# A two-layer graph kernel: short attribute pieces cut by partitions, softmax steps reordered, most node columns folded and normed ahead of the last chunk

**Profile.** How to read it: one execution, slowest core, us unless ns; L and a number is a source line. 1 busy time by engine, 2 the same in 40 slices (tenths; PEclk the granted TensorE clock), 3 DMA queues, 4 the chain that set the end, 5 groups by cost and what they waited for, 6 DMA issues and landing times.

```text
span 903.8 us, 27636 instructions
## 1 busy us (share of the span) xinstructions
PE 740.8 (82%) x9597; PEld 648.0 (72%) x9597; DVE 735.3 (81%) x1419; ACT 441.5 (49%) x1490; POOL 398.1 (44%) x380
## 2 busy tenths in 40 slices
PE   2457677677786037999999999999999999999964
PEld 2344445444432037999999999999999999999954
DVE  3898989999768819888898898898898899899711
ACT  2265666766622201355555455555555555555550
POOL 1300000000000177777767776777777777777000
PEclk9599999999988569999999999999999999999985
DMA  4000000000034211121111121121121121121000
GB/s 95 15 1 1 1 2 1 1 1 1 15 134 149 57 24 19 36 53 31 35 47 31 34 50 31 30 53 30 32 52 31 33 51 31 31 53 31 6 2 10
DMA packets 91981, 30.23 MB, mean 33 GB/s; under 512 B 77428, under 2 KB 86221, under 8 KB 91928
## 3 DMA queue, kind: packets, MB, share of 16 engines
q1 hardware_dynamic: 77744, 25.79, 11.0%
q0 software_dynamic: 11904, 3.26, 3.2%
q10 hardware_dynamic: 2280, 0.52, 0.3%
HBM read 28.76 MB, written 0.75 MB: 33 GB/s over the span
## 4 chain that ended last, share of the span: by engine, by line
PE 65%; DVE 20%; issue 5%; DMA 4%; ACT 2%; ACTq 1%; POOL 1%; DVEq 0%; SPq 0%; POOLq 0%
PE ps L1692 30%; PE ps L1712 22%; DVE window L1044 9%; PE ps L1526 4%; PE ps L1722 4%; DVE window L1050 4%; DMA window<-in_edge_attr 2%; PE ps L1555 2%; POOL arena L627 1%; DVE window L1080 1%; DMA arena<-x_tab,src_row 1%; DVE window L1083 1%; PE ps L1758 1%; ACT arena L852 0%; DVE window L1059 0%
## 5 line engine op out<-in xcount | busy, mean ns | idle before, releaser
L627 POOL DMA_INDIRECT arena<-x_tab,src_row x372 | 388.0, 1043 | 417.2 <-DMA x_tab<-arena 281.0
L1692 PE MATMUL ps<-arena 128*128 128x119 bf16 x5208 | 322.9, 218 | 26.9 <-DVE arena L1375 17.8
L1692 PEld LDWEIGHTS ps<-arena 128*128 128x128 bf16 x5208 | 306.3, 99 | 35.7 <-DVE arena L1375 18.3
L1712 PE MATMUL ps<-arena 128*90 128x128 f32 (+1 forms) x1612 | 239.3, 291 | 0.0
L834 ACT COPY arena<-ps 90x384 f32<-90x384 f32 (+1 forms) x217 | 98.2, 453 | 218.4 <-PE ps L1712 209.8
L1712 PEld LDWEIGHTS ps<-arena 128*90 128x90 f32 x1612 | 191.6, 159 | 7.6 <-issue 7.6
L1526 PE MATMUL ps<-window 128*128 128x300 bf16 (+2 forms) x812 | 116.4, 288 | 61.3 <-DVE window L1050 61.1
L728 ACT CAST arena<-ps 128x500 f32 x203 | 121.5, 598 | 78.0 <-PE ps L1529 58.3
L1403 DVE TENSOR_TENSOR arena<-arena,ps 128x768 f32<-128x768 f32 (+1 forms) x124 | 136.7, 1122 | 1.1
L1044 DVE TENSOR_TENSOR window<-iota_hi,doubled 128x800 bf16<-128x800 f16 (+1 forms) x232 | 131.9, 632 | 0.3 <-PE ps L1529 0.3
L1526 PEld LDWEIGHTS ps<-window 128*128 128x128 bf16 x812 | 64.9, 101 | 92.2 <-DVE window L1050 71.7
(11 more groups left out here) (180 smaller groups left out, 402.3 us busy)
## 6 DMA issues: line engine op xcount, KB each, us to landing
arena<-rem_tab SPq DMA_DIRECT2D x31, 448.0 KB
arena<-b_tab SPq DMA_DIRECT2D x403, 6.0 KB
window<-in_edge_attr SPq DMA_DIRECT2D x12, 512.0 KB, 4.2
arena<-x_tab,src_row POOLq DMA_INDIRECT x372
arena<-in_dst SPq DMA_DIRECT2D x1, 384.0 KB
arena<-in_src SPq DMA_DIRECT2D x1, 384.0 KB
arena<-in_edge_type SPq DMA_DIRECT2D x1, 384.0 KB
arena<-const_check ACTq DMA_DIRECT2D x1, 320.0 KB, 4.1
```

The costliest lines, as they stand in the source:

```text
L627: pool.indirect_dma_start(x_rows[:, k, j, :], None, x2_tab, bass.IndirectOffsetOnAxis(ap=src_row[:, t:t + 1], axis=0),).then_inc(s_r3[k], 16)
L1692: last = mm(PS[b][:, q * FX * HC:(q + 1) * FX * HC], src_oh[:, k, i // 3, t * P:(t + 1) * P], x2_parts[:, i // 3, i % 3].rearrange("p f h ...
L1712: last = mm(PS[FILL_BANK[i]][0:RELS, at + d0 * F:at + d1 * F], type_f[:, k, G * j + q, :], outer[q][:, k, j, :], start=(q == 0), stop=(q = ...
```

**Old kernel.**

| | before |
|---|---|
| median of 3 runs | 906.38 us |
| the profiled execution | 905.66 us, span 903.8 us |
| TensorE, VectorE, ScalarE, GpSimd busy | 740.8, 735.3, 441.5, 398.1 us |
| granted TensorE clock, mean of the span | 0.935 |
| granted clock, 370 to 860 us / 880 to 904 us | 1.00 / 0.50 |
| chain that ended last: PE, DVE, issue, DMA | 65%, 20%, 5%, 4% |
| attribute DMA from issue to landing, min / median / max | 3.7 / 4.2 / 10.3 us |
| TensorE idle ahead of the transposes behind the last attribute piece (L1653) | 8.7 us |

**Computes.**

```python
def _gin_conv(x, src, dst, eps, wa, ba, wb, bb, n_nodes):
    agg = jax.ops.segment_sum(x[src], dst, num_segments=n_nodes)
    h = (1.0 + eps) * x + agg
    return jax.nn.relu(h @ wa + ba) @ wb + bb

def _L0_gnn_ref(...):
    h = jax.nn.relu(_gin_conv(x, src, dst, eps1, w1a, b1a, w1b, b1b, n))
    h = _gin_conv(h, src, dst, eps2, w2a, b2a, w2b, b2b, n)
    return jax.nn.log_softmax(h, axis=1)

def _L1_gnn_ref(...):
    W_rel = jnp.matmul(w_comp, V).reshape(num_rels, in_dim, out_dim)
    h_src = h[src]
    z_src, z_dst, z_e = h_src @ Ws.T, h[dst] @ Ws.T, he @ Ws.T
    e = jnp.concatenate([z_src, z_e, z_dst], axis=1) @ Wa.T
    msg = jnp.einsum('ei,eio->eo', h_src, W_rel[rel_type]) * e
    return jax.ops.segment_sum(msg, dst, num_segments=n_nodes)

x = _layernorm(x + _L0_gnn_ref(x, ...))
x = _layernorm(x + _L1_gnn_ref(x, edge_attr_16, ...))
```

**Change tried.** An attribute piece with fewer than 128 partitions is loaded as two DMAs, 32 and 5 partitions, beside the rest row's. On ScalarE, Exp and Ln stand ahead of the two logit copies. On VectorE, x is added to the shifted logits, and two buffers are cleared, before the wait for Exp. The sync engine loads the first source digits once the second layer's dense products are done, and the relation weights behind them. The destination product of the node logits is made behind the source sum. Gather tables are made for all four chunks of nodes in one operation each, four operations in place of sixteen. Twenty of the 25 columns are folded into a bank of their own, normed and stored ahead of the last chunk's sum, the other five at the end.

```diff
+EARLY = DENSE[4][1]                     # 20 columns
+EARLY_CHUNKS = -(-GA * (AFTER[4] + 1) // (CW * G))
...
# sync engine
-            sp.wait_ge(s_sm, 1)
-            sp.dma_start(w_out[:, :, 0:F], w_tab.rearrange("(r i) o -> r i o", i=F)).then_inc(s_wr, 16)
...
             with sp.If(even > 0):
+                sp.wait_ge(s_den, 2 * ND)
                 spread_digits(0, 0)
                 spread_digits(1, 1)
+                load_weights()
                 sp.wait_ge(s_ab, 1)
...
-            sp.dma_start(out[0:top, :].rearrange("(c p) f -> p c f", p=P), tA[:, 0:NC - 1, :]).then_inc(s_out, 16)
+            sp.dma_start(out[0:EARLY * P, :].rearrange("(c p) f -> p c f", p=P), tA[:, 0:EARLY, :]).then_inc(s_out, 16)
+            sp.wait_ge(s_res, 2)
+            sp.dma_start(out[EARLY * P:top, :].rearrange("(c p) f -> p c f", p=P), tA[:, EARLY:NC - 1, :]).then_inc(s_out, 16)
...
# ScalarE
-            act.wait_ge(s_lT, 1)
-            nc.scalar.copy(logit[:, 0:512], PS[0][:, :]).then_inc(s_logit, 1)
-            nc.scalar.copy(logit[:, 512:], PS[1][:, 0:EDGE_COLS - 512]).then_inc(s_logit, 1)
             act.wait_ge(s_sm, 1)
             nc.scalar.activation(tB, tA, ACT.Exp).then_inc(s_exp, 1)
             act.wait_ge(s_sum, 1)
             nc.scalar.activation(st2[:, :], st1[:, :], ACT.Ln).then_inc(s_ln, 1)
+            act.wait_ge(s_lT, 1)
+            nc.scalar.copy(logit[:, 0:512], PS[0][:, :]).then_inc(s_logit, 1)
+            nc.scalar.copy(logit[:, 512:], PS[1][:, 0:EDGE_COLS - 512]).then_inc(s_logit, 1)
...
                 chunk_copies(WCHUNKS, 1, staged=False, typed=False)
+                root_of_early()
                 chunk_copies(WCHUNKS + 1, 0, staged=False, typed=False, filled=False)
...
# VectorE
+            x2N = x2_c[:, 0:NC, 0:F]
+            x_and_z = x2_rest[:, 0:NC, 0:F]
+            dve.wait_ge(s_sm, 1)
+            v.tensor_tensor(x_and_z, tA, xN[:, :, :], ALU.add).then_inc(s_xz, 1)
+            v.memset(w_out[:, :, F:], 0.0)
+            v.memset(x2_c[:, NC:, :], 0.0)
             dve.wait_ge(s_exp, 1)
             v.tensor_reduce(st1[:, :], tB, AX.X, ALU.add).then_inc(s_sum, 1)
+            dve.wait_ge(s_xz, 1)
             dve.wait_ge(s_ln, 1)
-            chain(v.tensor_tensor(tA, tA, row(st2), ALU.subtract))
-            chain(v.tensor_tensor(tA, tA, xN[:, :, :], ALU.add))
-            x2N = x2_c[:, 0:NC, 0:F]
-            v.memset(w_out[:, :, F:], 0.0)
-            v.memset(x2_c[:, NC:, :], 0.0)
+            chain(v.tensor_tensor(tA, x_and_z, row(st2), ALU.subtract))
             layer_norm(x2N, tA, 1).then_inc(s_x2, 1)
...
-                v.tensor_tensor(tB, x2N, u_rows[:, 2:3, :].broadcast_to([P, NC, F]), ALU.mult).then_inc(s_parts, 1)
                 dve.wait_ge(s_parts, 1)
                 v.tensor_reduce(x2_c[:, 0:NC, F], x2_rest[:, 0:NC, 0:F], AX.X, ALU.add).then_inc(s_ab, 1)
+                v.tensor_tensor(tB, x2N, u_rows[:, 2:3, :].broadcast_to([P, NC, F]), ALU.mult).then_inc(s_parts, 1)
...
-                for k in range(KC):
-                    last = v.tensor_copy(tables(0, k), chunks(x2_c, k))
-                last.then_inc(s_parts, 1)
+                v.tensor_copy(tables(0), chunks(x2_c)).then_inc(s_parts, 1)
...
-            dve.wait_ge(s_sT, 1)
-            chain(v.tensor_tensor(tA, by_node, x2N, ALU.add))
-            layer_norm(tA, tA, 2).then_inc(s_res, 1)
+            for h, (a, b) in enumerate(((0, EARLY), (EARLY, NC))):
+                dve.wait_ge(s_sT, h + 1)
+                chain(v.tensor_tensor(tA[:, a:b, :], by_node[h], x2N[:, a:b, :], ALU.add))
+                layer_norm(tA[:, a:b, :], tA[:, a:b, :], 2 + h, a, b).then_inc(s_res, 1)
...
# TensorE
+                def fold_nodes(h, c0, c1):
+
+                    for c in range(c0, c1):
+                        w = min(P, NODES - c * P)
+                        last = mm(PS[h][0:w, (c - c0) * F:(c - c0 + 1) * F], sums[:, c * P:c * P + w], fold_cols[:, :],
+                                  start=True, stop=True)
+                    last.then_inc(s_sT, 1)
+
+                pe.wait_ge(s_mask, WCHUNKS * QW)
+                pe.wait_ge(s_c3, EARLY_CHUNKS * CW + 1)
+                fold_nodes(0, 0, EARLY)
                 gather_and_sum(WCHUNKS, 1, here=False, ahead=False)
                 sum_chunk(WCHUNKS - 1, 0)
                 pe.wait_ge(s_c3, WINDOWS + 1)
-                for c in range(NC):
-                    w = min(P, NODES - c * P)
-                    last = mm(PS[0][0:w, c * F:(c + 1) * F], sums[:, c * P:c * P + w], fold_cols[:, :], start=True, stop=True)
-                last.then_inc(s_sT, 1)
+                fold_nodes(1, EARLY, NC)
...
# attribute pieces
-    yield (attr[top:top + tiles * P, :].rearrange("(t e) f -> t (e f)", e=P)[
-        :, q * ATTR_E * F:(q + 1) * ATTR_E * F], sb[0:tiles, :])
+    for t0, t1 in ((0, tiles),) if tiles == P else ((0, tiles // 16 * 16), (tiles // 16 * 16, tiles)):
+        yield (attr[top + t0 * P:top + t1 * P, :].rearrange("(t e) f -> t (e f)", e=P)[
+            :, q * ATTR_E * F:(q + 1) * ATTR_E * F], sb[t0:t1, :])
```

More of the change, by code:

```diff
@@ L81 @@
 AFTER = tuple(min(GROUPS - 1, -(-b * P * 13 // 200) + 4) if b < NC else GROUPS - 1 for _, b in DENSE)
+EARLY = DENSE[4][1]
+EARLY_CHUNKS = -(-GA * (AFTER[4] + 1) // (CW * G))
+assert EARLY_CHUNKS < WCHUNKS - 1
 assert TILES_A >= TILES and ACHUNKS % 2 == 1 and WA * NC <= 512
@@ L357, in build_gnn @@
         s_exp = sem("exp_done")
+        s_xz = sem("x_added")
         s_sum = sem("exp_sum")
@@ L507, in _, with load_weights @@
             load_attr(range(RING, ATTR_N))
-            sp.wait_ge(s_sm, 1)
-            sp.dma_start(w_out[:, :, 0:F], w_tab.rearrange("(r i) o -> r i o", i=F)).then_inc(s_wr, 16)
+            def load_weights():
+                sp.dma_start(w_out[:, :, 0:F], w_tab.rearrange("(r i) o -> r i o", i=F)).then_inc(s_wr, 16)
             def spread_digits(n, k):
@@ L548, in _ @@
             with sp.Else():
+                sp.wait_ge(s_sm, 1)
+                load_weights()
                 sp.wait_ge(s_split_t, 4)
@@ L572, in _ @@
             top = (NC - 1) * P
-            sp.dma_start(out[0:top, :].rearrange("(c p) f -> p c f", p=P), tA[:, 0:NC - 1, :]).then_inc(s_out, 16)
+            sp.dma_start(out[0:EARLY * P, :].rearrange("(c p) f -> p c f", p=P), tA[:, 0:EARLY, :]).then_inc(s_out, 16)
+            sp.wait_ge(s_res, 2)
+            sp.dma_start(out[EARLY * P:top, :].rearrange("(c p) f -> p c f", p=P), tA[:, EARLY:NC - 1, :]).then_inc(s_out, 16)
             sp.dma_start(out[top:NODES, :], tA[0:NODES - top, NC - 1, :]).then_inc(s_out, 16)
-            sp.wait_ge(s_out, 32)
+            sp.wait_ge(s_out, 48)
         @block.gpsimd
@@ L852, in copy_sum, with root_of_early @@
                 nc.scalar.copy(sums[:, bass.ds(at + 1, W - 1)], o[:, 1:W]).then_inc(s_c3, 1)
+            def root_of_early():
+                act.wait_ge(s_var, 2)
+                nc.scalar.activation(st2[:, 0:EARLY], st1[:, 0:EARLY], ACT.Sqrt).then_inc(s_sqrt, 1)
             def chunk_copies(n, k, staged=True, typed=True, filled=True, summed=True):
@@ L884, in _ @@
                 stages(2, src_row)
+                root_of_early()
             act.end_ifs()
-            act.wait_ge(s_var, 2)
-            nc.scalar.activation(st2[:, :], st1[:, :], ACT.Sqrt).then_inc(s_sqrt, 1)
+            act.wait_ge(s_var, 3)
+            nc.scalar.activation(st2[:, EARLY:], st1[:, EARLY:], ACT.Sqrt).then_inc(s_sqrt, 1)
         @block.vector
@@ L1172, in gin, with layer_norm @@
                 linear(2 * r + 1)
[L1174 to L1180, removed]
+            def layer_norm(o, i, k, c0=0, c1=NC):
+                each = lambda t: t[:, c0:c1].rearrange("p (c a) -> p c a", a=1).broadcast_to([P, c1 - c0, F])
+                square, s1, s2 = tB[:, c0:c1, :], st1[:, c0:c1], st2[:, c0:c1]
+                chain(v.tensor_reduce(s1, i, AX.X, ALU.add))
+                chain(v.tensor_scalar(s1, s1, 1.0 / F, None, ALU.mult))
+                chain(v.tensor_tensor(i, i, each(st1), ALU.subtract))
+                chain(v.tensor_tensor(square, i, i, ALU.mult))
+                chain(v.tensor_reduce(s1, square, AX.X, ALU.add))
+                v.tensor_scalar(s1, s1, 1.0 / F, EPS, ALU.mult, ALU.add).then_inc(s_var, 1)
                 dve.wait_ge(s_sqrt, k)
-                chain(v.reciprocal(st2[:, :], st2[:, :]))
-                return v.tensor_tensor(o, i, row(st2), ALU.mult)
+                chain(v.reciprocal(s2, s2))
+                return v.tensor_tensor(o, i, each(st2), ALU.mult)
             even = sorted_flag(dve)
@@ L1318, in gather_tables @@
             def gather_tables():
-                chunks = lambda t, k: t.rearrange("p (h k) f -> p k h f", k=KC)[:, k]
-                tables = lambda s, k: x2_parts[:, k, s].rearrange("p f h -> p h f")
+                chunks = lambda t: t.rearrange("p (h k) f -> p k h f", k=KC)
+                tables = lambda s: x2_parts[:, :, s].rearrange("p k f h -> p k h f")
```

(28 more changed lines are left out.)

**After the run.** New time over old: 0.9851, so faster.

The changed kernel takes 892.47 us (median of four runs, 889.62 to 898.12) against 906.8 us for the kernel before on the same occasion: a ratio of 0.9851, 95% interval 0.9821 to 0.9882, 14.3 us less. Four more runs gave 892.53 us. The prediction was 887 us, 19.5 us less, with a range of 881 to 893 us; the measured time lies at its upper end. The profiled execution, the fastest of the first four, took 889.62 us with a span of 887.6 us, 16.2 us under the span before.

A forecast was written before the change was run, and what follows sets the result against it. The prediction took a chain of waits on single engines around a stretch of busy TensorE, about 370 to 860 us, as the bound. Attributes 6.5, softmax nearly 3 and tail 10 us sum to 19.5 us: 887 us, range 881 to 893.

The forecast's parts named there:

- three places where time could be won: Attribute pieces, softmax and tail, each a stretch where one engine's work is waited for; 19.5 us in sum.
- The attribute pieces: VectorE's waits of 3.5 and 3.37 us before two short pieces vanish when cut in 32 and 5 rows; 6.5 us.
- The softmax: Exp first, addition and memsets into its wait, one product off the x2 store's path: 1.5 + 0.6 + 0.3 + 0.5, nearly 3 us.
- what is won ahead should reach the end: TensorE is busy from about 370 to 860 us with unchanged work, so time won before that should reach the end.
- slack for the gather tables: Gather tables aren't on the chain, since VectorE then waits 18.2 us for gathered rows.
- The price of the early fold: 40 early matmuls, nearer 5 us at full clock, go where TensorE waits some 4 us before a chunk's sum; costs 1 us.
- The full clock that the forecast counted on: The 40 early matmuls, 8.6 us at the row's pace, should be nearer 5 us at the full clock.
- The late fold and norm: Tail on 5 columns: fold from 10.71 to 2.1 us, nine VectorE steps from 4.7 to about 2.3 us.
- the 10 us forecast: Tail's total gain: 8.6 us from the fold plus 2.4 from the norm, less 1 for the early matmuls.
- The way to a slower time that the prediction named: Short pieces and gathered rows still late, slow-clock early fold stalls last sums beyond the tail's gain: about 909 us; slower 0.02.

**Why the prediction was right on the side and wrong on the size.**

The main cause of the measured outcome is work taken off the two ends of a steady stage that itself didn't change. In timed runs on one chip, the kernel before took 905.97 us, with the short attribute pieces cut alone 901.62 us, with everything but the tail (the softmax, the loads and the gather tables as well) 898.65 us, and with the early fold, norm and store as well 892.53 us: 4.4 us, 3.0 us and 6.1 us. The steady stage, from the first use of gathered rows to the last fills, took 520.2 us before and 520.0 us after. The forecast was 887 us, 19.5 us less than before; 14.3 us were measured. It named three places where time could be won, and all three gave some; it failed in two steps, what the early fold costs and how much of the time won ahead of the steady stage reaches the end.

- **The attribute pieces: right, a little low.** The prediction gave 6.5 us for the two waits of 3.5 us of VectorE on short pieces. The trace shows 7.3 us, with no wait left at them. Before the change the two pieces of 37 partitions kept VectorE until 8.2 and 11.7 us after their issue, and the DMA engines moved 23 GB/s in most slices while one of them was on its way, against up to 432 GB/s around the full ones. The mean busy share of the 16 engines was 0.07 then, about that of one engine. This agrees with the Trainium skill, *DMA: Bandwidth & Descriptors*, section "Why a DMA increments its semaphore by 16 and not by 1": a DMA uses the largest number of engines up to 16 that divides the slowest dimension of both sides, so 37 partitions would go to one engine, 32 to sixteen. The longest landing that the prediction quoted, 10.3 us, was not of a short piece but of a full one issued behind the two.
- **The softmax: right.** The prediction gave nearly 3 us for Exp ahead of two copies, and for an addition, two memsets and a product off the path to the x2 store. The trace shows 2.8 us.
- **The step "what is won ahead should reach the end": wrong by 2.35 us.** The store of the normed nodes was issued 10.68 us earlier, but the rows gathered from it were first used 8.33 us earlier. The prediction read the 18.2 us wait of VectorE on these rows as slack for the gather tables, and let what is won ahead of it pass on whole; but the time from the first gather to the use of its rows grew. In the kernel before, the rows were used 26.7 us after the first gather; with the attribute pieces alone 27.4 us, and in all six traces with the reordered softmax and the earlier loads 28.5 to 29.4 us. A first explanation, that the four wide table operations hold GpSimd's gathers up, is only right for the issue: with sixteen narrow operations the twelfth gather started 15.5 us after the first in place of 16.4 us, and the rows still came 28.9 us after it, at 891.9 us in all. The first gathers do take up to 2.2 us each where VectorE makes the tables beside them, and 0.94 us where it waits, which agrees with the Trainium skill, *GPSIMD Engine Reference*, section "8. Key points", that GpSimd shares its SBUF interfaces with VectorE. What makes the landing longer stays open. One candidate is a load of 448 KB, digits for a later chunk, which the sync engine issues while the rows still land, 20.2 us after the first gather before the change and 20.45 us after it; neither it nor the order of the loads was tried.
- **The price of the early fold: the step that failed most.** The prediction let the 40 early matmuls cost 1 us, since they would take 5 us where TensorE "waits some 4 us" before the sum of a chunk. Their length was near, 5.48 us in the first trace and 5.8 to 6.2 us in three others. The wait wasn't: TensorE's row in the kernel before shows 1.83 us ahead of the sum of chunk 29, the last but one of the 31, where the fold went. About 4 us is what the page counts ahead of all such sums together: 4.2 us, of which 1.83 us stand at this sum and 1.94 us at the last one. So the sum of chunk 29 came 3.4 us later behind its fills, and the sum of the last chunk another 0.6 us. With 36 of the 40 matmuls left out, the sum of chunk 29 came 5.44 us after the start of the fills in place of 8.86 us, and the kernel took 888.14 us in place of 892.53 us: 4.4 us, against the 1 us of the forecast. The full clock that the forecast counted on didn't last either: it was 0.81 in the early fold and 0.50 in the sum behind it, which took 2.31 us; with 36 matmuls left out that sum had 0.99 and took 1.27 us. The late fold and norm, 8.5 us and 2.2 us shorter, were priced right.
- **Two terms that weren't in the sum.** The early square root on ScalarE stands ahead of the copies of the last sums, and the fold behind them came 1.0 us later; with the root behind them the last fold was 8.68 us after the last sum in place of 9.66 us. And the end of the kernel, from the last norm step to the last store, fell from 4.59 to 2.64 us, as five columns and not 25 are stored there: 1.95 us that weren't counted. With all 25 stored at the end of the changed kernel again it was 4.6 us. It is luck that this gain makes up for other losses: without it the time would be about 894.4 us by estimate (892.47 + 1.95), over the stated range.

The tail is then 8.5 + 2.2 + 1.95 - 3.4 - 0.6 - 1.0 = 7.7 us in the trace, in place of the 10 us forecast. With 7.3 and 2.8 us at the front, less 2.35 us, and 0.2 and 0.6 us of stages that weren't changed, it makes the 16.2 us of the two spans; the timed runs show 14.3 us; the profiled execution was the fastest of its four. The way to a slower time that the prediction named didn't come as a whole: the short pieces weren't late, and the gathered rows were used 8.33 us earlier. But its slower clock came in part. The 40 early matmuls took 137 ns each, 5.48 / 40, at a granted clock of 0.81, and a matmul of the fold before 214 ns at 0.50. The last sums were held up by less than the tail gives back: with the fold, the norm and the store put back at the end the kernel took 898.65 us, 6.1 us more.

**What to carry to other kernels.**

Work that is moved from the end into a gap is free only up to the idle time that stands in brackets on the next row of the same engine; what is longer delays the chain by about as much. Here 5.48 us of matmuls stood in a gap of 1.83 us, and the sum behind them came 3.4 us later. Take that gap from the row of the one place, not from a total over all places. Look also at in-order engines off the main path: one operation of 0.23 us put ahead of ScalarE's last copies, whose addresses are loaded there, cost 1 us. And when a stage starts on a table just written to memory, price the gathers behind the store by their own stretch: an earlier store is not the same as rows as much earlier.

**What the runs showed of the hardware that was not expected.**

- Two DMAs of 37 partitions of 4 KB rows kept VectorE waiting until 8.2 and 11.7 us after their issue, and a full one of 128 partitions issued behind them landed after 10.3 us, where 4.2 us was usual; cut in 32 and 5 partitions, the short pieces were there within 4.7 us, and the longest landing seen of a full one was 4.7 us.
- The granted clock fell from 1.00 in the last fills of chunk 29 to 0.81, 0.77, 0.71 and 0.71 in the early fold behind them, in four traces, and was 0.50 in the sum behind the fold in all four.
- Twelve gathers issued within 15.0 to 16.6 us were used only 26.7 to 29.4 us after the first, and issuing the twelfth 0.9 us sooner brought nothing.
- The part of the kernel that the change doesn't touch, ahead of the attribute pieces, ended between 245.5 and 249.3 us in eight traces. It alone is as large a spread as several of the terms above, so differences between traces are taken from mark to mark and not from the start.
